# A two-pass attention stage and a recurrence on one core: an own step for the last second pass, the mixer in the bank of q, and half of the adds of y on VectorE

## The edit

Three things are changed. (1) The last image's second pass no longer runs through `step` with most of its parts switched off. It has a function `tail` of its own on every engine, with an order of its own, and two banks in turn for the product with `MT` (`o_b` and `k_b`) and for the transposed `x1o` (`x1T_b` and `q_b`). (2) The mixer's three products stand in `q_b`; they come last in a step of PE and wait for `q_sub` (VectorE has read q of this step); PE waits for their fetching ahead of the product of q in the next step, not ahead of the transposes of x. `D` is 7 instead of 6. (3) In the recurrence VectorE adds `y` to `x1_t` for the second half of the columns; GpSimd keeps the first half.

```diff
-D = 6
+D = 7
+        o_t, x1T_t = [o_b, k_b], [x1T_b, q_b]
...
+                n, end = self.b * NC + self.s - lag, (B if lag < NC else self.last) * NC
...
+                return 0 <= n < end
...
+            image(B - 1, FIRST)
+            for s in range(D):
+                step(Step(B, s, None, B - 1))
+            for s in range(HEAD):
+                if s < 5:
+                    step(Step(B, D + s, None, B - 1))
+                tail(Tail(s))
+            with eng.Fori(0, (NC - HEAD) // 4) as k:
+                for s in range(HEAD, HEAD + 4):
+                    tail(Tail(s, k))
+            for s in range(NC, NC + 6):
+                tail(Tail(s))
```

In the recurrence, on DVE (`scan_vector`) and on POOL (`scan_pool`):

```diff
+                    if not skip:
+                        dve.wait_ge(y_sb[1], (group + g + 1) * GS)
+                        dst = x1_t[p][:, CC:2 * CC, g * GS:(g + 1) * GS].rearrange("p (q x) u -> p q x u", x=XP)
+                        dve.tensor_tensor(dst, dst, y[1][:, g % RING, :, :].rearrange("p u (x q) -> p q x u", x=XP),
+                                          ALU.add).then_inc(slot_free[1], 1)
...
-                    for c in range(2):
-                        pool.wait_ge(y_sb[c], (group + g + 1) * GS)
...
+                    pool.wait_ge(y_sb[0], (group + g + 1) * GS)
```

On PE, in `step`:

```diff
-                    if S.at(4):
-                        pe.wait_ge(gT_sb, S.b)
...
                     if S.has(3):
                         pe.wait_ge(q_sub, S.upto(3))
+                    if S.at(4):
+                        pe.wait_ge(gT_sb, S.b)
...
+                if S.at(3) or S.at(4) or S.at(5):
+                    if S.has(2):
+                        pe.wait_ge(q_sub, S.upto(2))
+                    if S.s == 3:
+                        pe.wait_ge(gs_sb, S.b)
+                        pe.transpose(q_b[:, 0:C], Gs[:], ident[:]).then_inc(gT_ps, 1)
```

On PE, in `tail`, the product with `MT` and the transpose of `x1o`:

```diff
+                        pe.wait_ge(o_nrm, S.upto(2))
+                    for t in range(TL):
+                        i = pe.matmul(o_t[S.slot(0, 2)][:, tile(t)], qin[:, S.slot(0, 4), tile(t)], MT[:], start=True, stop=True)
...
+                        i = pe.transpose(x1T_t[S.slot(3, 2)][:, tile(t)], x1o[:, S.slot(3, 4), tile(t)], ident[:])
```

On ACT, `tail` scales `x1o` of the chunk 5 back, squares this chunk, and scales the chunk 1 back:

```diff
+                        i = act.activation(thT[:, p, t, 0:C], x1T_t[p][:, t * C:(t + 1) * C], ACT.Copy, scale=srstd[:, p, t:t + 1])
+                    act.activation(sq[:, p, :], o_t[p][:], ACT.Square).then_inc(o_sq, 1)
...
+                        i = act.activation(onT[:, p, t * C:(t + 1) * C], o_t[p][:, t * C:(t + 1) * C], ACT.Copy,
+                                           scale=orstd[:, p, t:t + 1])
```

More of the change, by code:

```diff
@@ L251, in build, with __init__, has, images @@
         TAIL = D + 5
[L253 to L268 removed]
+        class Tail(Step):
+            def __init__(self, s, k=None):
+                super().__init__(B - 1, s, k)
+            def has(self, lag):
+                if self.k is not None:
+                    assert lag <= self.s < self.s + NC - HEAD
+                return 0 <= self.s - lag < NC
+        def images(eng, step, tail):
+            def image(b, first):
+                for s in range(first):
+                    step(Step(b, s, None, B - 1))
+                with eng.Fori(0, (NC - first) // 4) as k:
+                    for s in range(first, first + 4):
+                        step(Step(b, s, k, B - 1))
+            image(0, FIRST)
+            image(1, FIRST)
+            with eng.Fori(2, B - 1) as b:
+                image(b, HEAD)
+            image(B - 1, FIRST)
[10 more added lines that the diff above has]
+                tail(Tail(s))
         def store_r(eng, half):
@@ L691, in _ @@
+            images(pe, step, tail)
             pe.wait_ge(bn_c, 1)
@@ L713, in step @@
                     act.copy(xh[:, S.slot(2, 2), :], kx_b[:]).then_inc(xh_sb, 1)
+                if S.at(4):
+                    act.wait_ge(gT_ps, S.b)
+                    act.copy(GT[:], q_b[:, 0:C]).then_inc(gT_sb, 1)
                 if S.has(A2):
```

175 lines of the change are left out of this document (124 added, 51 removed).

## The program it belongs to

```python
x = x + conv_attention(layernorm_over_channels(x))   # x: 16 images, 128 channels, 128*128 pixels
#   q, k, v = W_qkv x;  q = softmax over 32 channels of a head;  k = softmax over the pixels of an image
#   context = k v^T per head;  out = W_out (context q) + b_out;  normalised over channels, times g
t = tokens(x)                                         # 16 images x 16384 tokens of 128 channels
t = t + ffn(layernorm(t))
#   Wx = batchnorm(t W^T) over all tokens;  then a recurrence over the tokens of an image:
#   y_t = sigmoid(Wx_t + y_{t-1} V^T);  the result is y
x = image(t)
```

## Where the time went without the edit

| what | before |
|---|---|
| median of 3 runs | 5178.06 us (5173.80 to 5178.40) |
| the profiled execution | 5184.33 us, of which 5182.5 us span on the core |
| busy: PE, PEld | 4860.1 us (94%), 4492.2 us (87%) |
| busy: DVE, ACT, POOL | 4027.2 us (78%), 3900.3 us (75%), 3791.5 us (73%) |
| instructions | 147348 |

### One profiled run, no edit

The page is one execution under the profiler, slowest core; times in us unless marked ns, Lnnn a source line. Parts: engine busy times, 40 slices in busy tenths (PEclk is TensorE's granted clock), DMA queues, the critical chain, the costliest instruction groups (busy, mean ns, idle before and its releaser), DMA issues. The chain is left out here.

```text
span 5182.5 us, 147348 instructions
## 1 busy us (share of the span) xinstructions
PE 4860.1 (94%) x38766; PEld 4492.2 (87%) x38766; DVE 4027.2 (78%) x13465; ACT 3900.3 (75%) x10328; POOL 3791.5 (73%) x5133
## 2 busy tenths in 40 slices
PE   7899999999999999999999999999856999999996
PEld 6799988989898989989898989899745999999996
DVE  7899999989898999989999999999744444444442
ACT  5688888888888888888888888888743666666664
POOL 6687887878787888778787877888641766666764
PEclk9999999999999999999999999999998999999998
DMA  2355554545454545545454545555445498888987
GB/s 59 97 149 143 143 145 140 145 139 148 140 148 139 143 142 146 144 139 147 138 147 139 148 140 141 145 145 147 129 133 225 132 246 221 241 240 240 251 229 163
DMA packets 1692444, 821.30 MB, mean 158 GB/s; under 512 B 1095328, under 2 KB 1623584, under 8 KB 1689936
## 3 DMA queue, kind: packets, MB, share of 16 engines
q1 hardware_dynamic: 1690528, 816.80, 56.0%
q10 hardware_dynamic: 1584, 0.79, 0.1%
HBM read 413.17 MB, written 270.01 MB: 132 GB/s over the span
## 5 line engine op out<-in xcount | busy, mean ns | idle before, releaser
L482 POOL TENSOR_TENSOR x_t<-x_t,y 128x512 f32<-128x512 f32 x512 | 769.5, 1528 | 433.6 <-ACT y L416 433.6
L416 ACT ACTIVATE y<-bank,zbias 128x128 f32<-128x128 f32 x2112 | 776.9, 368 | 396.0 <-PE bank L382 263.9
L438 DVE TENSOR_TENSOR th_t<-x_t,bank 128x512 f32<-128x512 f32 x528 | 528.7, 1042 | 653.4 <-PE bank L353 571.3
L382 PE MATMUL bank<-y,VT 128*128 128x128 f32 x4216 | 868.8, 288 | 11.5 <-issue 10.9
L360 PE MATMUL bank<-th_t,WzT 128*128 128x128 f32 x4224 | 807.4, 277 | 18.3 <-DVE th_t L438 13.9
L642 PEld LDWEIGHTS bank<-WqT,xh 128*128 128x128 f32 x4096 | 538.7, 192 | 245.3 <-issue 245.3
L746 ACT ACTIVATE onT<-bank,orstd 128x128 f32<-128x128 f32 x2048 | 585.5, 369 | 199.4 <-POOL orstd L819 197.8
L382 PEld LDWEIGHTS bank<-y,VT 128*128 128x128 f32 x4216 | 671.5, 189 | 64.5 <-issue 18.5
L728 ACT ACTIVATE thT<-bank,srstd 128x128 f32<-128x128 f32 x2048 | 584.9, 370 | 175.9 <-POOL srstd L800 175.8
L360 PEld LDWEIGHTS bank<-th_t,WzT 128*128 128x128 f32 x4224 | 636.5, 193 | 21.7 <-DVE th_t L438 21.6
L800 POOL TENSOR_TENSOR srstd<-veps,minus_half 128x4 f32<-128x4 f32 x512 | 531.3, 1038 | 89.8 <-POOL veps L795 89.6
(11 more groups left out here) (130 smaller groups left out, 11190.2 us busy)
## 6 DMA issues: line engine op xcount, KB each, us to landing
xin<-in_x SPq DMA_DIRECT2D x512, 256.0 KB, 2.9
qin<-q_image SPq DMA_DIRECT2D x512, 256.0 KB, 2.7
x2in<-in_x SPq DMA_DIRECT2D x512, 256.0 KB, 2.9
x_scratch<-x1o SPq DMA_DIRECT2D x1024, 128.0 KB, 2.0
out<-x_t SPq DMA_DIRECT2D x256, 512.0 KB, 6.6
r_t<-r_scratch SPq DMA_DIRECT2D x51, 32.0 KB, 2.1
r_scratch<-rS ACTq DMA_DIRECT2D x3, 256.0 KB, 22.4
r_scratch<-rS SPq DMA_DIRECT2D x3, 256.0 KB, 21.8
```

Source lines behind the costliest of these rows:

```text
L382: pe.matmul(z_b[c][g % 2][:, u * CC:(u + 1) * CC], VT[:], last, start=False, stop=(u == GS - 1), skip_group_check=True).then_inc(pre_ps[c], 1)
L416: act.activation(y[c][:, g % RING, u, :], z_b[c][g % 2][:, u * CC:(u + 1) * CC], ACT.Sigmoid, bias=zbias[:]).then_inc(y_sb[c], 1)
L482: pool.tensor_tensor(dst, dst, y[c][:, g % RING, :, :].rearrange("p u (x q) -> p q x u", x=XP), ALU.add).then_inc(slot_free[c], 1)
```

## On the chip

Change in run time: -2.4%.

| | before | changed | ratio |
|---|---|---|---|
| median | 5178.23 us (4 runs) | 5054.37 us (5051.96 to 5058.21, 4 runs) | 0.976, 95% interval 0.975 to 0.978 |
| the profiled execution, its span | 5184.33, 5182.5 | 5051.96, 5050.1 | |

The change saves 124 us; 111 had been forecast (5067 us). The two spans differ by 132.4 us. To see where that went, each span is cut at two instructions that both kernels have: the product with MT in step 6 of image 16 (it begins at 3724.12 us before and at 3667.93 after), and the first product of the recurrence (3957.64 and 3827.62). With `D` = 6 the product of step 6 is the first of the last second pass, with `D` = 7 the last of the pass before it, so the added step counts in the second stage.

What follows compares the result with a forecast made beforehand. PE was taken to bound the mixed stage and recurrence, a dependent chain the last second pass. Terms -81 (last second pass), -40 (mixer), +10 (recurrence) sum to -111 us from 5178.1: 5067 us, range 5045 to 5096.

Steps and rivals of the forecast that it cites:

- Last second pass: Last image's second pass: two banks let the loop span two steps; -81 us.
- The step: One step of the last second pass: from 5.90 us down to 3.05 us, set by the engines' own work.
- the two bounds: Step of the last second pass: GpSimd's work 2.99 us and PE's 3.11 us, if transfers keep up.
- The added lag: D = 7: first product of the last second pass one old step (5.90 us) later; nothing taken for the front.
- The mixer: Mixed stage: 47.5 us of PE waits before x's transposes go, 7 us of `q_sub` waits come; -40 us.
- The recurrence: VectorE's half of the adds costs 0.8 us at 12 of 15 block ends, nothing inside blocks; +10 us.
- d: Recurrence: length of VectorE's add of its half, taken as 1.04 us, beginning when GpSimd's add ends.
- The estimate of 691 ns: Recurrence: VectorE's fp32 add of 512 elements by the skill page; would make the recurrence some 4 us better.
- Side by side: Recurrence rival: both engines' adds run at once, block ends cost nothing; 5056 us, chance 0.13.
- a slow add: Recurrence rival: VectorE's add takes over 1.5 us, PE waits in every group; 5098 us at 1.7 us, chance 0.13.
- a wait that moves to `q_sub`: Mixer rival: late `q_sub` costs 0.8 us per product, gain 11 instead of 40 us; 5096 us, chance 0.10.
- The transfers: Last second pass rival: DMA holds the step at 3.4 us, 10 us more; 5077 us, chance 0.12.

Runs made afterwards that it cites:

- tail alone: The kernel before with only the own step for the last second pass, D = 6: 5093.67 us, ratio 0.983.
- adds alone: The kernel before with only the second half of the adds on VectorE: 5190.65 us, ratio 1.0023.
- the run with both pairs ahead: Changed kernel, old roots earlier on GpSimd, VectorE's next-block scaling pairs both ahead of the adds of groups 14 and 15: 5085.77 us, ratio 0.982.
- The kernel with GpSimd's order changed: Changed kernel with each old chunk's root one place earlier on GpSimd, ahead of the new pass's root: 5045.46 us, ratio 0.975.

## Looking back

### Why the prediction was right, point by point

The forecast of 5067 us missed by 13, and part of that closeness is luck: in the two profiles the mixed stage gained 16 us more than forecast, the recurrence 12 more, and the last second pass 7 less.

- **Last second pass.** The step: 3.05 us forecast, 3.03 measured. GpSimd's own chain is 2.88 of it, so the lower of the two bounds was the one that counted. The start is what was wrong. The forecast put the first product one old step (5.90 us) behind the old pass's last, and then "In the first three steps each engine still has the end of the image before ahead of the new work, in order: by the same durations about 4.8 us a step". Measured were 9.36 us and 18.40 us for the three steps: 3.5 and 4.0 us more, about the difference between -73.8 and -81. On PE the old work was indeed ahead: the first product stands behind the old drain, and with the order turned round and the banks swapped it came at 4.3 us. On GpSimd it was the other way round: new work stood ahead of old, and putting that right gave back 7.3 us, in the three steps and behind them.
- **The added lag.** It was counted with the later start, and nothing was taken for the front. The steps give 5.84 - 1.95 = 3.9 us instead of 5.9, which no run of D alone shows.
- **The mixer.** The mechanism was right, the term mis-sized. Idle time was taken for the price of a stall; a stall also costs the 0.17 us by which products overlap, 7.7 us in 45. `q_sub` cost 5.1 us where 7 was taken, in a few longer waits and not in many short ones. 50 + 2 for the front of the added lag make 52 of the 56.2 us between the two profiles. The product of step 5 of image 16 begins at 3718.3, 3713.0 and 3714.9 us in the three profiles whose first stage is that of before (before, tail alone, adds alone), that of step 6 between 3666.0 and 3672.4 in the eleven with the changed one, so the rest is no more than profiles of one and the same first stage differ by.
- **The recurrence.** d = 1.04 us, starting when GpSimd's add ends, was right (1.08 alone, 2.05 beside GpSimd, ending 0.9 us after it). So was the place: block ends, and nothing inside a block. 0.63 us at every block end was found instead of 0.8 at 12 of them, which makes the forecast's +10 us all the same. Alone the adds cost 13 us, in the changed kernel 6 to 7. The two profiles show -2.4 because what the distances of the stores have above the least one fell from 16.3 to 6.0 us. That was not the adds' doing (15.1 in the adds alone, 7.4 in the changed kernel without them): waits behind the loop's jumps, which come and go from kernel to kernel, are a part of it, and the rest stays open. So it is luck that the stage came out below its forecast. The page "SBUF — State Buffer" of the Trainium skill, section "Who interferes with whom", had said that the two halves would be added one after the other; 1.08 against 2.08 us for the same instruction bears it out. The estimate of 691 ns from "VectorE: DVE Perf Modes", section "The TRN2 errata — SBUF-src ops pay a fixed extra latency per instruction", is too low for this add: 1.06 us on the mean with GpSimd idle. The add walks in strides; whether that is the reason was not tried.
- **Rivals.** Side by side, a slow add and a wait that moves to `q_sub` are ruled out by the run with all adds on VectorE and by the rows on L621 and L705. The transfers did not hold the last second pass. In the recurrence they were nearer than the forecast saw when it gave nothing for the earlier stores since "PE is the bound there": the chain of waits passes through a load of `x_t` at four block ends before and at six in the changed kernel, and the run with both pairs ahead shows what a later store costs.

### What to carry to other kernels

Price a stall of TensorE by the distance of the starts with and without it, not by the idle time: the overlap with the product ahead is lost as well. When two pipelines are joined at a seam, go through each engine's own order there and put ahead what the others wait for; the busy shares don't show it, and neither do they show a bound made of short dependent pairs (GpSimd at 85% all but held the step, PE at 97% didn't). Work split between VectorE and GpSimd on data in SBUF may be no split at all; first time it on VectorE alone, and before moving work around a block's end look at how much later the store behind it may start.

### What the hardware showed that was not expected

- PE had stood still for 5.66 us before 3684.00 in the changed kernel, and the products L723 at 3686.60 took 1.92 us instead of 1.06. The stretch behind the stall, columns as above with the granted clock third from the end:

```profile
3684.00:3690.00 6.00, 5.42 (x28) 5.23 (x28) 1.95 (x9) 1.45 (x5) 0.00 (x0) 0.63 0.05 18
```

0.63 of full speed lies between the two levels of 1.2 and 2.4 GHz. PE's three groups there (L681, L690, L723) took 1.09, 1.93 and 1.92 us instead of 0.63, 1.06 and 1.06, so the stall at the seam was paid for a second time, with some 2.2 us of PE's time, right behind it. The kernel with GpSimd's order changed doesn't escape that; there the stretch falls ahead of its first product (the same three groups took 1.08, 1.93 and 1.25 us), and from 3682 to 3690 the clock was 1.00:

```profile
3676.00:3682.00 6.00, 3.85 (x20) 3.69 (x20) 1.94 (x10) 1.91 (x7) 1.67 (x5) 0.72 0.00 1
```

That is why its first product comes 1.24 us later than the changed kernel's (10.60 against 9.36 us after the old pass's last).
- Each of the twelve jumps of the loop over images makes a step of 9.8 to 11.2 us where others take 7.05 to 7.30, before and after alike; PE's first product behind most of the jumps of the recurrence's loop waits 1.3 to 2.1 us for nothing that the trace names, in nearly all of these kernels.
